# A two-layer transformer tower: row maxima as one even stream, and batch 0's projection and routing in the last attention unit

## The edit

Each layer's row maxima are placed at equal distances over all slots of units 0 to 7 (`ahead` slots before the unit in which they are needed), where before they filled the first 12 of 18 slots of a unit in layer 0 and the first 30 of 36 in layer 1. The buffers for the maxima are doubled, as two units' maxima can be open. Batch 0's projection and routing steps go into the last unit with a gap of one step. Batch 0's scatters come on GpSimd after all attention steps. The first pairs and their weight copies are no longer inside batch 1's routing but behind it.

```diff
-            full = 4
+            self.ahead = 7
...
-            full = 10
+            self.ahead = 8
...
     def sequence(self):
+        span = 3 * self.ne
+        maxima = sorted([((v - 1) * span - self.ahead + i * span / self.nm, ("max", v, i))
+                         for v in range(1, NU) for i in range(self.nm)] +
+                        [(v * span - self.ahead + 1.5, ("maxrow", v)) for v in range(1, NU)])
+        seq = [("max", 0, i) for i in range(self.nm)]
+        early = [m for at, m in maxima if at < 0]
+        seq += early[:2] + [("maxrow", 0)] + early[2:]
         for u in range(NU):
+            for g in range(self.ne):
+                rest = [("values", u, g - 1)] if g else [("values", u - 1, self.ne - 1)] if u else []
+                if g == 1 and u:
+                    rest.append(("turn", u - 1, 1))
+                if g == self.last[0] + 2:
+                    rest.append(("turn", u, 0))
+                for k, part in enumerate(([("scores", u, g, 0)], [("scores", u, g, 1)], rest)):
+                    slot = span * u + 3 * g + k
+                    seq += part + [m for at, m in maxima if slot <= at < slot + 1]
+        return seq + [("values", NU - 1, self.ne - 1), ("turn", NU - 1, 1)]
...
-        mA = sb("mA", [P, G4, 8])
+        mA = sb("mA", [P, 2, G4, 8])
...
-        seq1 = weave(seq1, seq1.index(("turn", 3, 1)) + 1, 6, project_steps(0) + route_steps(0))
-        seq1 = weave(seq1, seq1.index(("scores", NU - 1, 1, 0)), 1,
-                     [("xscat", 0, t, k) for t in range(8) for k in range(TOP1)])
+        seq1 = weave(seq1, seq1.index(("scores", NU - 1, 0, 0)), 1, project_steps(0) + route_steps(0))
...
-                    elif what == "xscat":
-                        scatter(*i)
...
-            for t in range(8):
-                for k in range(TOP1):
-                    scatter(1, t, k)
+            for b in range(B):
+                for t in range(8):
+                    for k in range(TOP1):
+                        scatter(b, t, k)
...
-                        if i[0] == 1:
-                            first_weights(i[1])
                         pick_of(*i)
...
-            for q in range(EARLY[-1][-1] + 1, len(PAIRS)):
+            dve.wait_ge(wbig_in, 16 * 8)
+            for q in range(len(PAIRS)):
                 pair_weights(q)
...
-                        if i[0] == 1:
-                            pairs(-2, 4)
                         ranks(*i, at)
...
-                        if i[0] == 1:
-                            pairs(4, 6)
                         owners(*i, at)
...
-            pairs(6, len(PAIRS))
+            pairs(-2, len(PAIRS))
```

More of the change, by code:

```diff
@@ L40 @@
 NXG, NY, NW, NYG = 4, 3, 3, 3
-EARLY = ((0, 1, 2), (3,), (4,), (5,), (6,), (7,))
 NPS = 4
@@ L85, in __init__ @@
         self.cuts = [g for g, e in enumerate(self.exps) if layer == 1 and e[1] * P >= e[0] * QW]
[L86 to L106, removed]
-    def sequence(self):
-        seq = [("max", 0, i) for i in range(self.nm)] + [("maxrow", 0)]
-        for u in range(NU):
[L112 to L121, removed]
+    def sequence(self):
+        span = 3 * self.ne
[5 more added lines that the diff above has]
+        seq += early[:2] + [("maxrow", 0)] + early[2:]
+        for u in range(NU):
+            for g in range(self.ne):
[8 more added lines that the diff above has]
+        return seq + [("values", NU - 1, self.ne - 1), ("turn", NU - 1, 1)]
@@ L308, in lm_tower @@
         rank = sb("rank", [P, 8])
-        mA = sb("mA", [P, G4, 8])
-        mB = sb("mB", [P, G4, 4])
-        mbf = sb("mbf", [P, G4, 8], BF16)
+        mA = sb("mA", [P, 2, G4, 8])
+        mB = sb("mB", [P, 2, G4, 4])
+        mbf = sb("mbf", [P, 2, G4, 8], BF16)
         mT = sb("mT", [32, 3, P], BF16)
@@ L776, in max_step @@
                     if layer == 0:
-                        o = mbf[:, hd:hd + per, qt]
+                        o = mbf[:, v % 2, hd:hd + per, qt]
                     else:
-                        o = mA[:, hd:hd + per, qt] if k0 == 0 else mB[:, hd:hd + per, qt - 4]
+                        o = mA[:, v % 2, hd:hd + per, qt] if k0 == 0 else mB[:, v % 2, hd:hd + per, qt - 4]
                     nc.vector.tensor_reduce(o, ps[:, bank, 0:per * w].rearrange("p (j k) -> p j k", j=per),
@@ L789, in max_step @@
                     else:
-                        nc.vector.tensor_copy(mbf[:, :, 0:4], mA[:, :, 0:4])
-                        nc.vector.tensor_tensor(mbf[:, :, 4:8], mA[:, :, 4:8], mB[:, :, :], ALU.max)\
+                        nc.vector.tensor_copy(mbf[:, v % 2, :, 0:4], mA[:, v % 2, :, 0:4])
+                        nc.vector.tensor_tensor(mbf[:, v % 2, :, 4:8], mA[:, v % 2, :, 4:8], mB[:, v % 2, :, :], ALU.max)\
                           .then_inc(m_in[layer], 1)
@@ L911, in attention_dve @@
                     elif what == "xpick":
-                        if i[0] == 1:
-                            first_weights(i[1])
                         pick_of(*i)
                     elif what == "xrank":
-                        if i[0] == 1:
-                            first_weights(4)
                         scan_ranks(*i, *at[:2])
                     elif what == "xslot":
-                        if i[0] == 1:
-                            first_weights(5)
                         slots_of(*i)
@@ L1125, in pair_weights @@
                 ins.then_inc(w_in, 1)
[L1127 to L1131, removed]
             attention_dve(1)
@@ L1526, in max_row @@
                     bank = ring_bank(at)
-                    pe.transpose(ps[0:32, bank, 0:64].bitcast(BF16), mbf[:].rearrange("p j q -> p (j q)"),
+                    pe.transpose(ps[0:32, bank, 0:64].bitcast(BF16), mbf[:, v % 2, :, :].rearrange("p j q -> p (j q)"),
                                  identb[:]).then_inc(mx_mm[layer], 1)
```

## The computation

```python
h = tok(x)                                        # (2, 1024, 256)
h = h + sparse_attn(_layernorm(h))                # 16 heads of 16, 307 keys per batch
h = h + moe8(_layernorm(h))                       # 8 experts, top 2, and a shared one
# L1 attention
att = jnp.einsum('bhqd,bhkd->bhqk', q, k) * SCALE # causal
att = jax.nn.softmax(att, axis=-1)
y = jnp.einsum('bhqk,bhkd->bhqd', att, v)         # (2, 16, 1024, 16)
h = h + y_flat @ w_proj + b_proj
# L1 ffn
gates = jax.nn.sigmoid(xt @ expert_sel.T)         # xt: layernorm(h), (2048, 256)
sel_val, sel_idx = jax.lax.top_k(gates, 4)
out = sum over the 4: sel_val * relu(xt @ keys[e]) @ values[e]
h = h + out
```

## Where the time went without the edit

| what | value |
|---|---|
| time, median of 3 runs | 1163.14 us |
| lowest of the 3 | 1158.89 us |
| the profiled execution's own time / its span | 1160.3 us / 1158.6 us |
| TensorE (PE), VectorE, ScalarE, GpSimd busy in the span | 82%, 57%, 46%, 26% |
| layer 0 attention, 220 to 240 us: PE, VectorE, ScalarE busy | 18.19, 13.41, 12.87 us |
| layer 1 attention, 618 to 862 us: PE busy | 111.21 + 112.02 us |
| PE time of batch 1's projection and gates (L1536, L1549, L1558, L1569) | 1.9 + 7.1 + 3.7 + 4.2 us |

### Profiler output for the unedited kernel

One profiled execution on the slowest core, in us unless ns is written; L12 is line 12 of the kernel. 1 busy time (PEld: TensorE's weight loads), 2 busy tenths in 40 slices (PEclk: granted clock), 3 DMA queues, 4 the chain that ended last, 5 costly groups with the idle time before them and its releaser, 6 DMA issues. The chain is left out here.

```text
span 1158.6 us, 16756 instructions
## 1 busy us (share of the span) xinstructions
PE 945.4 (82%) x5534; PEld 538.1 (46%) x5542; DVE 665.4 (57%) x1706; ACT 531.5 (46%) x793; POOL 304.6 (26%) x376
## 2 busy tenths in 40 slices
PE   4868899999999898887779999988884878999810
PEld 2434333333485565563324333444321367898810
DVE  2394547667175667655487777668760145335523
ACT  1222245666634565553305666646452434566510
POOL 7664200000000010103312222212128304725255
PEclk9978759999989999998868999999996779999965
DMA  4016304231299300003913434304002376989743
GB/s 137 14 55 109 78 13 67 37 59 14 57 276 287 96 1 1 1 1 110 176 42 56 55 56 56 55 2 56 1 14 91 144 287 215 316 254 298 238 145 109
DMA packets 111725, 118.08 MB, mean 102 GB/s; under 512 B 12048, under 2 KB 96192, under 8 KB 110624
## 3 DMA queue, kind: packets, MB, share of 16 engines
q1 hardware_dynamic: 104048, 95.20, 33.0%
q0 software_dynamic: 7600, 21.90, 6.5%
HBM read 65.40 MB, written 54.42 MB: 103 GB/s over the span
## 5 line engine op out<-in xcount | busy, mean ns | idle before, releaser
L1199 ACT ACTIVATE arena<-ps 128x1024 f32<-128x1024 f32 (+5 forms) x288 | 243.8, 881 | 222.5 <-PE ps L1476 221.8
L1515 PE MATMUL ps<-ks,arena 96*128 96x307 bf16 (+4 forms) x640 | 185.4, 346 | 18.9 <-DVE mA L780 6.4
L1476 PE MATMUL ps<-arena,ks 97*128 97x512 bf16 (+5 forms) x576 | 160.4, 371 | 5.1 <-DMA arena<-mT 4.4
L1493 PE MATMUL ps<-arena 128*32 128x512 f32 (+5 forms) x1152 | 142.7, 569 | 19.4 <-POOL arena L635 16.0
L780 DVE TENSOR_REDUCE mA<-ps 128x1 f32<-128x512 f32 (+3 forms) x216 | 132.5, 664 | 42.6 <-PE ps L1520 34.1
L1515 PEld LDWEIGHTS ps<-ks,arena 96*128 96x128 bf16 x640 | 59.6, 102 | 149.6 <-DVE mbf L780 48.8
L780 DVE TENSOR_REDUCE mbf<-ps 128x1 bf16<-128x307 f32 x256 | 102.2, 472 | 32.8 <-PE ps L1515 32.8
L1124 DVE COPY tail<-wbig 128x512 f32 x128 | 56.0, 438 | 87.2 <-issue 55.2
L1476 PEld LDWEIGHTS ps<-arena,ks 97*128 97x128 bf16 (+2 forms) x576 | 57.3, 114 | 62.7 <-issue 27.1
L657 POOL DMA_INDIRECT sorted_x<-xn,wk_sb x64 | 63.8, 996 | 77.3 <-DVE wk_sb L885 59.3
L712 POOL DMA_INDIRECT oN<-sorted_y,wk_sb x64 | 62.5, 977 | 76.6 <-DMA sorted_y<-tail 48.3
(11 more groups left out here) (195 smaller groups left out, 1506.7 us busy)
## 6 DMA issues: line engine op xcount, KB each, us to landing
sorted_x<-wk_sb SPq DMA_DIRECT2D x8, 2048.0 KB, 17.4
ks<-sorted_x SPq DMA_DIRECT2D x64, 256.0 KB, 4.2
sorted_y<-tail SPq DMA_DIRECT2D x64, 256.0 KB, 3.5
arena<-q_parts SPq DMA_DIRECT2D x96, 128.0 KB, 4.4
wbig<-in_e_w SPq DMA_DIRECT2D x8, 1024.0 KB, 13.1
q_parts<-arena SPq DMA_DIRECT2D x16, 384.0 KB, 2.5
ks<-k_parts SPq DMA_DIRECT2D x48, 128.0 KB, 7.1
k_parts<-arena SPq DMA_DIRECT2D x8, 384.0 KB, 2.5
```

Of the source, the lines that this page charges most:

```text
L1199: nc.scalar.activation(pT[0:n, g % 2, 2 * pair:2 * pair + 2, 0:w], ps[0:n, 2 * pair:2 * pair + 2, 0:w], ACT.Exp).then_inc(p_in[layer], 1)
L1476: mm = pe.matmul(ps[0:n, 2 * pair + j, 0:w], ks[0:QROWS + 1, a, hd, c * chunk:c * chunk + n], qs[0:QROWS + 1, a, hd, qh * QW + q0:qh * QW ...
L1493: mm = pe.matmul(ps[32 * j:32 * j + 32, 6, q0:q0 + w], vst[0:n, a, c, j, :], pT[0:n, g % 2, j, 0:w], start=(g in plan.first), stop=(g in p ...
L1515: mm = pe.matmul(ps[:, bank, j * w:(j + 1) * w], qs[0:QROWS, a, hd + j, qt * P:(qt + 1) * P], ks[0:QROWS, a, hd + j, k0:k0 + w], start=(j ...
```

## On the chip

New time over old: 0.943, so faster.

The changed kernel takes 1091.26 us (median of 4 runs, 1088.18 to 1093.25) against 1161.02 us. The ratio is 0.943, 95% interval 0.935 to 0.950: it is faster by 70 us, far beyond what was forecast. One of the four executions of the kernel before took 4788.86 us and is left out of the ratio. The ratios compare fast executions alone, and so differ a little from those of the medians.

The account below looks back on a forecast made before the run. TensorE was taken to set the pace where the change acts. The terms summed as 1160 - 10 - 3 - 17 - 7 + 8 = 1131 us, taken as 1134, 8 in 10 between 1114 and 1154.

Parts of the forecast that it names:

- the even stream of maxima: Attention units: even spacing saves some 1.5 us per layer 0 unit, 10 us over seven, and about 3 us in layer 1.
- the projection's move: Batch 0's projection leaves layer 1's units 4 to 6, freeing 17 us, and adds 17 to 20 us to the last unit.
- The scatters out of the last unit: Layer 1's last unit, 56 us with masks queued behind scatters, needs about 30 us without them; 49 with the projection.
- The end: After attention: first pairs start about 36 us later, 64 pairs need 160 us; 196 to 198 us instead of 189, 8 lost.
- The slower case: Last unit stalls to 65 us, stream gains nothing, delayed scatters hold pairs back 30 us: about 1170 us; slower: 0.04.

Follow-up runs that it names:

- The stream alone: The kernel before with only the new even order of maxima and the doubled buffers, projection, scatters and first pairs left in place: 1123.78 us, ratio 0.973.

## Looking back

### Why the prediction was wrong

The forecast was 1134 us, a gain of 26 us; the gain was 70. The direction was right and the stages were the right ones, but two terms of the sum were far too small: the even stream of maxima at well under half of its value, and the projection's move, which was priced at nothing.

**The main cause: the even stream of maxima, 33 of the 70 us and the largest part.** Attention runs in 8 units per layer, each of four heads of one batch, and the row maxima of the next unit lie among the steps of a unit. I had put their even spacing at 13 us (1.5 us per unit in layer 0, 3 us in all of layer 1, because that stream "was already nearly even"). The kernel before with the new order of maxima alone took 1123.8 us against 1157.1, 33 us less (23 to 41 by the interval of the ratio); the changed kernel with the packed order put back took 1124.4 us, 33 us more than with it. In the trace of the first of these, layer 0's units gained 16.5 us (forecast 10) and layer 1's 18.5 us (forecast 3). A steady unit went from 20.84 to 18.37 us in layer 0 and from 32.03 to 29.81 us in layer 1. Two errors are in that step. First, I took TensorE's busy time (18.2 of 20 us, 223 of 244 us) for a floor and left only the idle rest to be won, of which I counted a part. Afterwards a unit held less time than TensorE's busy time before, with the same matmuls in it (19.2 us busy in a 21 us window before, 18.2 us in 18.5 us after), although the record of one matmul was as long as before (300 and 298 ns for those of the maxima): the records overlapped less when the stream stalled. Second, I judged the layer 1 stream by how full its slots were, 30 of 36, and not by the wait at its end. With the packing kept and only the step that turns the maxima put two steps later, the kernel took 1141.1 us against 1157.1 (ratio 0.988), and units shrank by 1.0 to 1.1 us. With packing alone put back into the changed kernel, a layer 1 unit grew from 29.81 to 30.99 us. In layer 1 the gain of a unit is therefore about half a hidden wait and half spacing. In layer 0 the late turning step gave 1.1 of 2.47 us; the rest was not divided between spacing and the earlier start.

**The scatters out of the last unit: mechanism and size near.** I read that the last unit (56 us) was long because GpSimd's masks queue behind scatters, and that without scatters it should need about 30 us. That was right: with the scatters and first pairs behind attention and the projection still in units 4 to 6, it took 32.3 us; and with the scatters kept but the last unit's masks left out, 30.4 us, both at a granted clock of 1.00. The forecast for this part was 26 us less in the last unit and 8 us more after it, 18 in all; it measured 23.8 less and 2.7 more, 21. The Trainium skill, PSUM — Partial Sum Buffer, section "Engine vs sequencer instructions", says that GpSimd's queue is strict FIFO; this case's trace agrees, with 16.0 us in which TensorE waited for masks in that unit before the change.

**The projection: its load in both places was too small.** I took 17 us out of units 4 to 6 and put 17 to 20 us into the last, so that the move came to nothing. By the traces it cost those three units 30.2 to 30.5 us, and 23.8 us in the last unit (32.3 to 56.1 us). Of the 23.8 us, 18.9 are TensorE busy (45.4 us against 26.5 without the projection) and 5 are added waiting; of the 30.5 us, 19.4 are TensorE busy (111.0 us in units 4 to 6, 91.6 in units 1 to 3) and 11 waiting. I had counted 16.9 us of work and hardly any wait, though each step of that chain goes through VectorE or ScalarE and TensorE has its matmuls in one fixed list. The longest wait in the last unit, 5.2 us, is for VectorE's top-4 picks. So the last unit ended at 56 us and not at the 49 us forecast, while units 4 to 6 gave 13 us more. The move of the projection alone is worth 11 us by the medians (1102.5 us with it put back, 1091.3 us as changed) and 5 us by the stretches of the two traces. Waits of the changed kernel in its last unit:

```profile
PE ps L1549 <- DVE wo_sb L840: 5.2, 1, 5.2
...
PE ps L1528 <- DVE xn L814: 2.7, 1, 2.7
```

**The end: mechanism and size near.** I expected the first pairs 36 us after attention, 2.5 us a pair, and 8 us lost. The first tile is turned 37.9 us after attention's end (881.8 less 843.9 us), 64 pairs take 154.5 us, 2.4 each, and the stretch from attention's end to the last pair grows from 188.8 to 192.4 us: 3.6 us lost. The tenth of a microsecond per pair, 64 times, is most of the difference.

**The slower case** was put at about 1170 us, but its own terms (17 us out of units 4 to 6, 9 us into the last unit, pairs 30 us later) make 1182. The last unit took 56 us and not 65, so it did not come to that.

**The sum in short:** stream 33 us (forecast 13), scatters and first pairs with the longer tail 21 us (forecast 18), projection 11 us (forecast a loss of 2); that is 66 us from the 1157.1 us which the kernel before took beside these runs; the other 4 us are its own spread between sets of runs.

### What to carry to other kernels

In a fixed order of steps that every engine follows, a burst of work (here the packed maxima) costs the waits inside it and the wait of the step that needs its last result. Look for that step first, since moving it by two places gave 13 to 16 us here with one number changed. Do not put a slow queue's bulk work (scatters of 1.3 us each) ahead of the small step that another engine waits for: 32 of them made a unit of 32 us last 56. And TensorE's busy share was no bound on what better order could win, as short stalls lay inside its overlapping records: 19.2 us busy before in a unit that afterwards took 18.4 us.

### What was not expected of the hardware

The granted clock has a low stretch at the start of layer 0's attention. It falls between 120 and 130 us, where TensorE (busy for 8.2 of 10 us before, 8.3 after) begins unit 0's maxima, without scores or values between them. Its length differs: the clock is 0.50 from 130 to 160 us in the kernel before, and 1.00 from 150 us on in the changed one. The window of the kernel before:

```profile
150.00:160.00 10.00, 10.00 (x37) 3.38 (x35) 5.94 (x15) 4.10 (x4) 0.00 (x0) 0.50 0.00 0
```

And that of the changed kernel:

```profile
150.00:160.00 10.00, 9.81 (x62) 3.94 (x61) 7.89 (x22) 6.79 (x8) 0.00 (x0) 1.00 0.01 2
```

The stream alone, with the same layer 0 code as the changed kernel, had the long form, and its layer 0 took 136.5 us instead of 129.1; the three other profiles with the even stream had the short one (the changed kernel, that with the projection put back, that without masks). All four with packed maxima had the long form (the kernel before, that with the late turning step, and the changed kernel with the packed order or with packing alone put back). Some 7 us of the 23.9 us that layer 0 shows in the two traces are therefore the clock, and whether the order of steps has a part in it stays open. The Trainium skill, Trainium Architecture — The Big Picture, section "What this means for kernel authors", says that TensorE runs at 1.2 or 2.4 GHz depending on recent activity; the windows show both levels, 0.50 and 1.00. At the lower one TensorE is busy for 10.00 of 10 us and does less: 37 matmuls start there and not 62, and in the kernel with the stream alone, whose layer 0 code is that of the changed kernel, 36.
